# Moving the projection evictions to ScalarE and the output-mask multiplies to VectorE in a retention and gated-attention block

**Trace summary.** The page is one execution under the profiler, slowest core; times in us unless marked ns, Lnnn a source line. Parts: engine busy times, 40 slices in busy tenths (PEclk is TensorE's granted clock), DMA queues, the critical chain, the costliest instruction groups (busy, mean ns, idle before and its releaser), DMA issues.

```text
span 8321.9 us, 70772 instructions; the slowest of 8 cores (8286.5 to 8321.9 us)
## 1 busy us (share of the span) xinstructions
PE 5060.2 (61%) x19224; PEld 2047.7 (25%) x19224; DVE 3459.1 (42%) x10257; ACT 1084.5 (13%) x1645; POOL 622.8 (7%) x1382
## 2 busy tenths in 40 slices
PE   4777884274575565565558787843655755654654
PEld 1222221132232222222222222212322222222222
DVE  4555455543334333333345554545443333333333
ACT  2000002021021021022010000020210210210220
POOL 0000000001101101101100000000011011011011
PEclk9666655576666666665655656555666656666656
DMA  2000000000000000000120000000000000000001
GB/s 56 10 4 8 4 1 8 4 10 10 4 7 10 4 10 7 7 4 1 41 48 8 7 6 4 0 8 4 10 10 4 7 10 5 9 7 7 4 0 41
DMA packets 114299, 84.72 MB, mean 10 GB/s; under 512 B 55519, under 2 KB 105058, under 8 KB 113922
## 3 DMA queue, kind: packets, MB, share of 16 engines
q0 software_dynamic: 101536, 45.49, 4.7%
q1 hardware_dynamic: 12386, 34.71, 1.2%
HBM read 108.90 MB, written 16.78 MB: 15 GB/s over the span
## 4 chain that ended last, share of the span: by engine, by line
PE 55%; DVE 24%; issue 10%; POOL 7%; ACT 3%; DVEq 1%; DMA 1%; SPq 0%; ACTq 0%; POOLq 0%
PE PA L946 12%; PE PA L642 7%; POOL ztk L1128 6%; PE PA L1065 6%; PE PB L1052 5%; PE PB L605 5%; PE PA L1164 4%; DVE gac L981 3%; PE PBF L1142 3%; DVE zp L1147 2%; PE PB L547 2%; DVE sts L612 2%; DVE xT L1171 2%; PE PA L525 2%; ACT ETb L1057 2%
## 5 line engine op out<-in xcount | busy, mean ns | idle before, releaser
L1057 ACT ACTIVATE ETb<-PB,smc 128x512 bf16<-128x512 f32 x1024 | 694.8, 687 | 4099.4 <-PE PB L1052 4098.0
L946 PE MATMUL PA<-wb,xnT 128*128 128x320 bf16 x6144 | 990.8, 330 | 196.5 <-DVE q5t L952 194.1
L1142 PE MATMUL PBF<-identb,ztk 128*128 128x128 bf16 (+1 forms) x768 | 207.6, 270 | 1183.1 <-POOL ztk L1128 936.9
L946 PEld LDWEIGHTS PA<-wb,xnT 128*128 128x128 bf16 x6144 | 653.6, 107 | 519.2 <-issue 201.4
L605 PE MATMUL PB<-qtp,kTp 64*128 64x512 bf16 x1280 | 672.3, 578 | 144.6 <-DVE sts L612 72.2
L952 DVE CAST q5t<-PA 128x320 bf16<-128x320 f32 x768 | 377.2, 491 | 816.8 <-PE PA L946 799.6
L1128 POOL TENSOR_SCALAR ztk<-otok,mdt 128x64 bf16<-128x64 bf16 x1280 | 535.1, 441 | 2394.9 <-DVE otok L1121 2394.4
L1065 PE MATMUL PA<-ETb,vag 128*65 128x512 bf16 x1024 | 602.1, 588 | 82.0 <-ACT ETb L1057 80.9
L642 PE MATMUL PA<-sts,vtok 128*64 128x512 bf16 x1280 | 624.7, 611 | 20.1 <-DVE sts L620 17.4
L1147 DVE COPY zp<-PBF 128x128 bf16<-128x128 bf16 (+1 forms) x768 | 171.6, 223 | 992.2 <-PE PBF L1142 992.2
L1052 PE MATMUL PB<-qfT,kfT 64*128 64x512 bf16 x1024 | 561.7, 560 | 8.2 <-DVE gac L968 6.0
(11 more groups left out here) (214 smaller groups left out, 4362.3 us busy)
## 6 DMA issues: line engine op xcount, KB each, us to landing
wb<-Wkv POOLq DMA_DIRECT2D x32, 640.0 KB, 6.9
xs<-x SPq DMA_DIRECT2D x32, 512.0 KB
y<-ys SPq DMA_DIRECT2D x32, 512.0 KB
wb<-Wq POOLq DMA_DIRECT2D x16, 640.0 KB, 6.9
wqt<-Wqkv POOLq DMA_DIRECT2D x16, 256.0 KB, 4.6
wkt<-Wqkv POOLq DMA_DIRECT2D x16, 256.0 KB, 6.0
wvt<-Wqkv POOLq DMA_DIRECT2D x16, 256.0 KB, 7.3
wo_hat<-Wo_hat POOLq DMA_DIRECT2D x1, 1280.0 KB, 15.9
```

Source lines behind the costliest of these rows:

```text
L946: mmq = pr.emit("tensor", (lambda aa, tt, bk, pa2: lambda te: te.matmul(PA[:, bk * 512:bk * 512 + 320], xnT[:, aa * T + tt * 128:aa * T + ...
L1057: ex_prev[j] = pr.emit("scalar", (lambda jj, p2: lambda sc: sc.activation(out=ET[:, jj * 512:(jj + 1) * 512], in_=PB[:, p2 * 512:(p2 + 1) ...
L1142: tpz = pbf_wr(bank2, (lambda tt, l2, w2, rb2, bk: lambda te: te.transpose(PBF[rb2:rb2 + w2, bk * 1024 + 256:bk * 1024 + 256 + 128], z_tok ...
```

**Old kernel.**

- time, median of 3 runs: 8331.92 us (8320.54 to 8346.01)
- the profiled execution: 8323.56 us, span of its slowest core 8321.9 us
- PE busy: 5060.2 us (61%)
- DVE busy: 3459.1 us (42%)
- ACT busy: 1084.5 us (13%)
- POOL busy: 622.8 us (7%)
- mean granted TensorE clock, cores 0 to 7: 0.629 to 0.634
- chain that ended last: PE 55%, DVE 24%, issue 10%, POOL 7%, ACT 3%

**Computes.**

```python
ss = sigmoid(x @ Ws).reshape(b, t, H, E); sd = sigmoid(x @ Wd).reshape(b, t, H, E)
ms = topk_mask(ss, 3); md = topk_mask(sd, 3)
ss_g = ss * ms; sd_g = sd * md
q5 = (x @ Wq).reshape(b, t, H, E, DH)
kv = (x @ Wkv).reshape(b, t, 2, H, E, DH); k5, v5 = kv[:, :, 0], kv[:, :, 1]
q = einsum('bthed,bthe->bhtd', q5, sd_g)
k = einsum('bthed,bthe->bhtd', k5, ss_g)
v = einsum('bthed,bthe->bhtd', v5, ss_g)
attn = softmax(einsum('bhid,bhjd->bhij', q * DH ** -0.5, k), axis=-1)
out = einsum('bhij,bhjd->bihd', attn, v)
o5 = einsum('bthd,dm->bthm', out, Wo).reshape(b, t, H, E, DIM)
y = einsum('bthem,bthe->btm', o5, md)
```

**Patch.** Two instructions change their engine. The eviction of a projection tile (128 x 320, PSUM to `q5tok`) goes from VectorE to ScalarE, and the five mask multiplies of an output tile (128 x 64 each, `otok` to `z_tok`) go from GpSimd to VectorE. Their operands, waits and places in the order of emission stay.

```diff
-                    ev_pj[t] = pr.emit("vector", (lambda tt, bk: lambda v: v.tensor_copy(
+                    ev_pj[t] = pr.emit("scalar", (lambda tt, bk: lambda sc: sc.copy(
                         out=q5tok[:, tt * 320:(tt + 1) * 320],
-                        in_=PB[:, 0:1] if False else PA[:, bk * 512:bk * 512 + 320]))(t, bank),
+                        in_=PA[:, bk * 512:bk * 512 + 320]))(t, bank),
                         waits=[mmq])
...
                 for ee in range(EF):
-                    gp_t = pr.emit("gpsimd", (lambda tt, e3: lambda g: g.tensor_scalar(
+                    gp_t = pr.emit("vector", (lambda tt, e3: lambda v: v.tensor_scalar(
                         out=z_tok[:, (tt % 2) * 320 + e3 * 64:(tt % 2) * 320 + (e3 + 1) * 64],
                         in0=otok[:, (tt % 2) * 65:(tt % 2) * 65 + 64],
                         scalar1=mdt[:, tt * EF + e3:tt * EF + e3 + 1], scalar2=None,
```

**Outcome.** New time over old: 0.9486, so faster.

| | before | after |
|---|---|---|
| time, median of 10 runs each | 8325.31 us | 7889.61 us (7870.62 to 7969.22) |
| ratio | | 0.9486, 95% interval 0.946 to 0.9511 |
| the profiled execution | 8323.56 us | 7892.89 us |

By the ratio the change took 428 us (407 to 450) off. The forecast was 7950 us, a gain of 382 us; the time lies in the forecast range, 20 us above its lower end.

A forecast was written before the change was run, and what follows sets the result against it. The prediction took the output tiles' mask multiplies to stand on the chain while TensorE and VectorE wait; 333 + 35 + 30 - 15 = 383 us saved gives about 7950 us, range 7870 to 8080 us.

The forecast's parts named there:

- The step per tile: Output tiles of the second half's gated attention: mask multiplies on VectorE save 1.2 to 1.4 us each, about 333 us over 256.
- The hand-overs: Between DVE and POOL around an output tile's mask multiplies: both shrink to one short step on DVE.
- The first term: First head, once per batch: the projection of about 18 us runs beside gate and mask work, about 35 us in all.
- The second: After projections of a third kind that no attention follows: VectorE begins the first gating pass during the projection, about 30 us.
- 15 us allowed for evictions that delay exponentials: On ScalarE: an eviction ending just ahead of an exponential delays it a little, a loss of 15 us.
- 400 to 500 forecast: Projection evictions on ScalarE: 320 columns need 400 to 500 ns, from 604 ns for a 512-column ACT cast.
- The other side: Granted clock falls from 0.633 to 0.58: matmuls grow some 460 us, ending near 8400 us; slower given 0.03.

**Why the prediction was right, and where a term was off.**

**The main cause.** The kernel became 428 us faster (ratio 0.9486) because the five mask multiplies of each of 256 output tiles, which stood on the chain while TensorE and VectorE waited, take 0.83 us on VectorE where GpSimd took 2.09 us. With the multiplies moved alone the kernel took 7977.82 us against 8331.47, ratio 0.959 or about 342 us of the gain. With each multiply done twice on VectorE it took 8062.48 us, 173 more than the changed kernel, or 185 where the die with the shorter time is compared run by run. The 1280 added steps of 0.146 us make 187: each step on that chain goes to the end nearly in full.

**The step per tile was under-sized.** The prediction put the saving for a tile at 1.2 to 1.4 us and counted with 1.3 (333 us). From copy to copy a tile took 5.23 us and now takes 3.85, 1.38 less, or 353 us. Two things were off. The five multiplies were put at 0.9 us, from a step of 0.16 us between multiplies of the same size with float32 output; those of the change have bf16 output and a step of 0.146 us, and the five take 0.83. And from the start of the transpose that feeds the `otok` copy to the copy it was 0.39 us and is 0.32, which the prediction did not have.

**The hand-overs did not shrink.** The prediction said that both hand-overs, from VectorE's copy to GpSimd and from there on, would shrink to one short step; its 1.3 us holds about 0.1 for that, beyond the 1.2 of the multiplies. They gave 0.06 us in all: from the start of the copy to the first multiply 0.36 us before and 0.30 after, from the last multiply to the transpose 0.15 us in both. VectorE's next instruction waited for its own copy almost as long as GpSimd had. The step for a tile came out near the forecast because this was a small part of it, and, by luck, because the 0.07 us ahead of the copy made up for it.

**The evictions gave what was counted for them.** Moved alone they brought the kernel to 8270.37 us, ratio 0.9908, 77 us with an interval of 45 to 109; the prediction had 35 + 30 - 15 = 50. The first term, the first head's projection beside the gate and mask work, measured 19 and 18 us in the two batch entries, 37 in all: in the first, the first gating multiply came 119.7 us after the first matmul before and 100.65 after, and 119.15 us with the first head's evictions back on VectorE. That kernel took 7914.05 us, 24 more than the changed one, or 37 where the die with the shorter time is compared run by run. The second, the first gating pass under a running projection, is seen in the traces alone: from the start of the last eviction of a value projection to the reduction behind the gating it was 15.60 us and is 13.23 us. At six such places in a batch entry that is some 28 us in all. Little of the 15 us allowed for evictions that delay exponentials was needed: TensorE's idle time before the matmuls that sum the values, ended by an exponential, was 80.9 us before and 81.6 after, and 90.2 with the evictions moved alone. An eviction on ScalarE took 426 ns, within the 400 to 500 forecast. So the terms by the traces add to 353 + 37 + 28 = 418 us, where the forecast had 383; that lies within the measured gain of 428 us (407 to 450).

The Trainium skill, page "ScalarE: Activation LUTs", section "What ACT_TABLE_LOAD costs", gives 186 ns plus 0.833 ns for a column for an ACTIVATE whose scale and bias are constants. For 320 columns an estimate by this page is 453 ns; the trace, which lists this copy as a CAST, has 426 ns, 6% less, and the measured number stands.

**Where the idle column misleads.** TensorE's idle time before the projections' matmuls fell by 152 us, which one could take for the gain of the evictions; a forecast made so, 110 to 150 us for them moved alone, missed the 77 measured. Most of it had only moved: 111 us of it came back ahead of the transposes of queries and keys. At the start of the gated attention a wait of 97 us became one of 20 and, ahead of the next transposes, one of 71, since VectorE's gate work has to end before either way. What was gained there is the 18 us of projection that now run beside it.

**The other side.** The forecast named a lower granted clock as the way to a slower kernel. It did not come: the cores had 0.629 to 0.634 before and have 0.634 to 0.645, with matmuls busy for 5060.2 and 5052.4 us.

**Which engine for short multiplies.** One multiply of 64 bf16 columns took 441 ns on GpSimd and 241 ns on VectorE. In a row, from start to start, they followed each other after 0.41 us and 0.146 us, a ratio of 2.8.

The Trainium skill, page "GPSIMD Engine Reference", section "Engine selection", says that VectorE is the engine for elementwise work, with GpSimd about 2x slower for two inputs and "1-input is roughly line-rate". The trace agrees with the choice of engine, but this multiply has one input tensor, and at 64 columns it took GpSimd 2.8 times VectorE's step; the measurement decides.

**What to carry to other kernels.**

Where short operations stand alone on the chain, price them by their step in a row, taken from the same shape and type on the engine in question, and count how often the chain passes them: that product was most of the gain. Do not count on a saved hand-over from putting producer and consumer on one engine; here it was 0.06 us of 1.38. An idle time that a releaser ended is not the gain of removing that releaser: look at what the next wait behind it is, as with the wait of 97 us here, of which 19 were gained.

**What the runs showed of the hardware.**

From the transpose of an output tile to its copy into `otok` the start-to-start time was mostly 0.39 us with the multiplies on GpSimd and 0.32 us with them on VectorE, in the kernels with one move as in those with both or none. In the program the copy of a head's third tile and of every later one waits for GpSimd's semaphore as well as TensorE's, and with the multiplies on VectorE that wait falls away; the second tile of a head, which has no such wait, took 0.32 us before too (2752.05 to 2752.37), in all 16 heads of the profiled core's two batch entries. So a second wait that was long satisfied seems to cost 0.07 us. This is read from the traces and was not tried by itself.
